# A mixture of experts that runs only the chosen experts, on rows gathered by expert

### What does this kernel compute?

```python
G, E = (4, 8)            # D = 128, H = 512, GK = EK = 2
x = inp.reshape(-1, d)
gw = _topk_gate(x @ wg_group, GK, G)          # softmax of the two highest, else 0
z = _layernorm(x, ln_g, ln_b)
out = zeros_like(x)
for g in range(G):
    iw = _topk_gate(z @ wg_inner[g], EK, E)
    moe = zeros_like(z)
    for e in range(E):
        h = relu(z @ W1[g, e] + b1[g, e])
        moe = moe + iw[:, e:e + 1] * (h @ W2[g, e] + b2[g, e])
    y = _layernorm(z + moe, gln_g[g], gln_b[g])
    out = out + gw[:, g:g + 1] * y
return out.reshape(b, t, d) + inp
```

### What was edited?

Routing is now done once for all 920 tokens, in two halves of four tiles of 128 (the last has 24 rows). Each token has four picks (two groups times two experts), 3,680 pairs in all. TensorE counts the pairs of each expert and ranks each pair with products of one-hot rows; each expert's pairs start at a multiple of 128 rows (an expert without pairs still has one block), which gives at most 60 blocks. `tokens` and `places` hold, for each row of each block, which token it reads and where its result goes. The split tokens are stored in `zrows`. GpSimd gathers 128 rows for a block and scatters its 128 results to `yrows`, where the four results of a token lie side by side. TensorE reads the block's expert number into a register and addresses the weights by it, and turns the gathered rows by transposes; biases enter as products with a one-hot column. At the end `yrows` is loaded with plain loads, and the four results are weighted, summed and normalized in fp32. The weights of all 32 experts are in one tile, of which the LSTM's inputs and first weights use the rear; the tail of the LSTM stage also loads all tokens instead of one tile's.

Cut to its core:

```diff
-        w1 = sb("w1e", [P, 2, NEXP - FIRST_EXPERTS, FH], F16)
-        w2 = sb("w2e", [P, 2, NEXP - FIRST_EXPERTS, HC, P], F16)
+    NH = 2
+    PICKS = 4
+    NBLK = (N * PICKS + NEXP * (P - 1) + NEXP // P) // P
+    EARLY = 6
+    RING = 4
+    NHALF = 2 * (NCH - FIRST_CHUNKS)
+    FRONT = 2 * EARLY
+    zrows = nc.dram_tensor("zrows", [NTOK, 2 * P], F16, kind="Internal").ap()
+    yrows = nc.dram_tensor("yrows", [N * PICKS + NBLK * P, P], F32, kind="Internal").ap()
...
         @block.sync
+            for i in range(NT):
+                n = rows(i)
+                sp.dma_start(yg[0:n, i, :, :].rearrange("p q d -> p (q d)"),
+                             yrows[i * P * PICKS:(i * P + n) * PICKS, :].rearrange("(p q) d -> p (q d)", q=PICKS))\
+                    .then_inc(yg_in[i], 16)
...
         @block.gpsimd
+            pool.wait_ge(z_out, 16 * NH)
+            pool.wait_ge(tokens_done, 1)
+
+            def gather(b):
+                if b >= RING:
+                    pool.wait_ge(zg_turned, b - RING + 1)
+                nc.gpsimd.indirect_dma_start(out=zg[:, b % RING, :, :].rearrange("p k d -> p (k d)"), out_offset=None,
+                                             in_=zrows[:, :],
+                                             in_offset=bass.IndirectOffsetOnAxis(ap=tokens[:, b:b + 1], axis=0))\
+                    .then_inc(zg_in[b % RING], 16)
+
+            def scatter(b):
+                pool.wait_ge(evicted, b + 1)
+                nc.gpsimd.indirect_dma_start(out=yrows[:, :], in_=yb[:, b % RING, :], in_offset=None,
+                                             out_offset=bass.IndirectOffsetOnAxis(ap=places[:, b:b + 1], axis=0))\
+                    .then_inc(y_out[b % RING], 16)
+
+            for b in range(RING - 1):
+                gather(b)
+            for b in range(NBLK):
+                if b + RING - 1 < NBLK:
+                    gather(b + RING - 1)
+                scatter(b)
...
         @block.tensor
+            def up(b):
+                expert[b] = pe.value_load(ids[0:1, b:b + 1], min_val=0, max_val=NEXP - 1)
+                if b >= 3:
+                    pe.wait_ge(hid_low, b - 2)
+                if low_before(b):
+                    pe.wait_ge(chunk_low, low_before(b))
+                pe.wait_ge(zT_done, b + 1)
+                to = pH[b % 3]
                 for c in range(HC):
+                    cut = slice(c * P, (c + 1) * P)
+                    pe.matmul(to[:, cut], b1t[:, cut], chosen_by(b, 0), start=True, stop=False)
                     for wp, zp in TERMS:
-                        mm = pe.matmul(pH[n % DEPTH][:, c * TT:(c + 1) * TT], expert(n)[0][:, wp, c * P:(c + 1) * P],
-                                       zTp[:, u, zp, 0:TT], start=(wp + zp == 0), stop=(zp == 1))
+                        w = ew[:, bass.ds(expert[b], 1), wp, cut].rearrange("p a n -> p (a n)")
+                        mm = pe.matmul(to[:, cut], w, zT[:, b % 3, zp, :], start=False, stop=zp == 1)
                 mm.then_inc(up_ready, 1)
...
+            for b in range(NBLK):
+                if b + 2 < NBLK:
+                    turn(b + 2)
+                if b + 1 < NBLK:
+                    up(b + 1)
+                down(b)
...
         @block.scalar
+            def high(b):
+                act.wait_ge(up_ready, b + 1)
+                if b >= 3:
+                    act.wait_ge(down_ready, b - 2)
+                nc.scalar.activation(hh[:, b % 3, 0, :], pH[b % 3][:, :], ACT.Relu).then_inc(hid_high, 1)
...
         @block.vector
+            for h in range(NH):
+                for i in each(h):
+                    for q in range(PICKS):
+                        k = i * PICKS + q
+                        nc.vector.tensor_scalar(rowhot[:, k, :], iotar[:, :], rowf[:, k:k + 1], None, ALU.is_equal)
+                        ins = nc.vector.tensor_scalar(blkhot[:, k, :], iotab[:, :], blkf[:, k:k + 1], slotv[:, k:k + 1],
+                                                      ALU.is_equal, ALU.mult)
+                ins.then_inc(hots_done, 1)
...
+            def low(b):
+                dve.wait_ge(hid_high, b + 1)
+                nc.vector.scalar_tensor_tensor(out=hh[:, b % 3, 1, :], in0=pH[b % 3][:, :], scalar=0.0,
+                                               in1=hh[:, b % 3, 0, :], op0=ALU.max, op1=ALU.subtract).then_inc(hid_low, 1)
+
+            def evict(b):
+                dve.wait_ge(down_ready, b + 1)
+                if b >= RING:
+                    dve.wait_ge(y_out[b % RING], 16 * (b // RING))
+                nc.vector.tensor_scalar(yb[:, b % RING, :], pO[b % 2][:, 0:P], 1 / (FSCALE * FSCALE), None, ALU.mult)\
+                    .then_inc(evicted, 1)
+
+            low(0)
+            for b in range(NBLK):
+                if b + 1 < NBLK:
+                    low(b + 1)
+                evict(b)
+                if FRONT + b < NHALF:
+                    split_low(FRONT + b)
...
+            blend(0)
+            for i in range(NT):
+                if i + 1 < NT:
+                    blend(i + 1)
+                close(i)
```

More of the change, by code:

```diff
@@ L637, in load_chunk, with chunk_part, lstms @@
     return sp.dma_start(to.rearrange("p (n c d) -> p n c d", n=CH, d=P), src)
[L640 to L648, removed]
+def chunk_part(ew, c, part):
+    n = c // 2 * CH
+    return ew[:, n:n + CH, c % 2 * 2 + part, :]
+def lstms(nc, used, XN, state, hist, hist1, w0, u0, w1, u1, bw, bias, RHS, CNT, masked, first, L, own_states, experts, gbt, small):
     X, Y, Z = range(3)
@@ L1219, in mixture @@
[L1219 to L1230, removed]
+        work = sb("work", [P, 4608])
+        xf = work[:, 0:1024].rearrange("p (t d) -> p t d", d=P)
@@ new lines, in mixture @@
+        lg2 = sb("lg2", [P, NT * NG1, E])
+        cand = sb("cand", [P, NT * NG1, E])
+        top = sb("top", [P, 2, NT * NG1])
+        first = sb("first_e", [P, 2, NT * NG1])
+        gap = sb("gap", [P, NT * NG1])
+        share = sb("share", [P, 2, NT * NG1])
+        hot = sb("hot", [P, 2, NT * NG1, E])
+        hot5 = hot[:, :, :, :].rearrange("p k (t g) e -> p k t g e", g=NG1)
+        share3 = share[:, :, :].rearrange("p k (t g) -> p k t g", g=NG1)
+        gsel = sb("gsel", [P, NT, G])
@@ new lines, in mixture @@
+        blkf = sb("blkf", [P, NT * PICKS])
+        tokens = sb("tokens", [P, NBW], U32)
+        places = sb("places", [P, NBW], U32)
+        placef = sb("placef", [P, 4, NBW])
+        dump = sb("dump", [P, NBW])
+        dumpi = sb("dumpi", [P, NBW], I32)
+        slot = sb("slot", [P, 2, NT * PICKS])
+        slotv = sb("slotv", [P, NT * PICKS])
+        sloti = sb("sloti", [P, NT * PICKS], I32)
+        iota8 = sb("iota8", [P, Q, E])
+        turns = sb("turns", [P, 4 * P])
+        moe = turns[:, :].rearrange("p (u s d) -> p u s d", s=2, d=P)
@@ L1232, in mixture @@
+        banks = [psum(f"bank{k}") for k in range(8)]
+        pA = banks[0:2]
+        pB = banks[2:4]
+        pL, pR, pC, pT = banks[4:8]
+        pH = banks[0:3]
+        pO = banks[3:5]
+        pZ = [banks[5], banks[7]]
+        pM = [banks[3], banks[4]]
+        pG = [banks[0], banks[1], banks[2], banks[6]]
         chunk_in = [sem(f"chunk_in{k}") for k in range(SLOTS)]
@@ L1264, in mixture @@
[L1264 to L1267, removed]
+        sel_done = sem("gsel_done")
+        picked_done = sem("picked_done")
+        chosen_done = sem("chosen_done")
+        counted = sem("counted")
+        nbi_done = sem("nbi_done")
+        ranked = sem("ranked")
+        prod_done = sem("prod_done")
+        posf_done = sem("posf_done")
+        pos_done = sem("pos_done")
+        cut_done = sem("cut_done")
@@ L1283, in mixture @@
+        part_done = sem("part_done")
         res_done = sem("res_done")
-        res_out = sem("res_out")
+        res_out = [sem(f"res_out{k}") for k in range(2)]
         block = ctx.enter_context(nc.Block())
[L1288 to L1305, removed]
+        def rows(i):
+            return LAST if i == NT - 1 else P
+        def tiles(h):
+            return slice(h * HT, (h + 1) * HT)
+        def gates(h):
+            return slice(h * Q, (h + 1) * Q)
+        def low_before(b):
+            last = min(b, NEXP - 1)
+            return 0 if last < FIRST_EXPERTS else 4 * ((last - FIRST_EXPERTS) // CH + 1)
@@ L1307, in _, with half_parts @@
+        def half_parts(h):
+            c, e = FIRST_CHUNKS + h // 2, h % 2
+            return (stage[:, c % SLOTS, e * FH:(e + 1) * FH], chunk_part(ew, c, 0)[:, e, :], chunk_part(ew, c, 1)[:, e, :])
+        NHALF = 2 * (NCH - FIRST_CHUNKS)
+        FRONT = 2 * EARLY
         @block.sync
         def _(sp):
[L1309 to L1315, removed]
@@ L1317, in _, with load @@
-            load(1)
-            for k in range(SLOTS, SPLITS):
-                sp.wait_ge(chunk_low, k - SLOTS + 1)
-                load_chunk(sp, stage, W1, W2, FIRST_CHUNKS + k).then_inc(chunk_in[k % SLOTS], 16)
[L1321 to L1325, removed]
+            def load(k):
```

(170 more changed lines are left out.)

877 lines of the change are left out of this document (458 added, 419 removed).

### What does the profiler show before the change?

How to read it: one execution, slowest core, us unless ns; L and a number is a source line. 1 busy time by engine, 2 the same in 40 slices (tenths; PEclk the granted TensorE clock), 3 DMA queues, 4 the chain that set the end, 5 groups by cost and what they waited for, 6 DMA issues and landing times. The chain is left out here.

```text
span 1448.0 us, 77990 instructions; the slowest of 8 cores (1443.3 to 1448.0 us)
## 1 busy us (share of the span) xinstructions
PE 1246.4 (86%) x32023; PEld 1183.0 (82%) x32023; DVE 1174.2 (81%) x6218; ACT 963.9 (67%) x4679; POOL 121.8 (8%) x356
## 2 busy tenths in 40 slices
PE   4577766588788999979999999999667999999998
PEld 4577655477777899979999999999656999999997
DVE  6588865489766788878888888888769999999998
ACT  4588755466544555545555555555369999999997
POOL 5244300000000000000000000000011111111100
PEclk9799977799999999999999999999879999999999
DMA  8200000233300000000000000000013000000000
GB/s 174 58 7 7 5 2 2 76 97 98 84 4 4 4 5 5 5 4 5 5 5 5 5 5 5 5 5 5 4 46 107 6 6 3 6 7 6 5 3 6
DMA packets 36862, 32.30 MB, mean 22 GB/s; under 512 B 3145, under 2 KB 31255, under 8 KB 36445
## 3 DMA queue, kind: packets, MB, share of 16 engines
q1 hardware_dynamic: 36494, 27.18, 7.4%
HBM read 26.22 MB, written 0.95 MB: 19 GB/s over the span
## 5 line engine op out<-in xcount | busy, mean ns | idle before, releaser
L796 PE MATMUL zX<-hist,u 128*128 128x64 f16 x5376 | 240.6, 195 | 57.2 <-DVE hist L1003 41.0
L1468 ACT ACTIVATE hid<-pH,b1c 128x115 f32<-128x115 f32 x1024 | 272.7, 363 | 14.5 <-PE pH L1396 10.7
L796 PEld LDWEIGHTS zX<-hist,u 128*128 128x128 f16 x5376 | 190.1, 98 | 84.7 <-DVE hist L1003 76.5
L796 PE MATMUL zY<-hist,u 128*128 128x64 f16 x5376 | 233.0, 194 | 0.0
L796 PEld LDWEIGHTS zY<-hist,u 128*128 128x128 f16 x5376 | 190.1, 99 | 0.0
L1645 DVE TENSOR_TENSOR hidp<-hid,hidp 128x460 f16<-128x460 f32 x256 | 160.7, 628 | 8.7 <-ACT hidp L1473 8.3
L796 PE MATMUL zZ<-hist,w 128*128 128x64 f16 x3720 | 147.4, 193 | 0.0
L796 PEld LDWEIGHTS zZ<-hist,w 128*128 128x128 f16 x3720 | 132.7, 98 | 0.0
L1408 PE MATMUL pO<-room,hidp 128*115 128x128 f16 x1728 | 122.5, 220 | 10.5 <-DVE moe L1655 10.5
L796 PE MATMUL zX<-XN,w 128*128 128x64 f16 x2772 | 120.9, 194 | 9.2 <-issue 9.2
L916 ACT ACTIVATE tcZ<-state 128x64 f32<-128x64 f32 x155 | 39.8, 257 | 129.1 <-DVE state L995 129.1
(11 more groups left out here) (229 smaller groups left out, 3289.2 us busy)
## 6 DMA issues: line engine op xcount, KB each, us to landing
stage<-in_L_ffn_W SPq DMA_DIRECT2D x32, 512.0 KB, 4.4
own<-x SPq DMA_DIRECT2D x115, 4.0 KB
room<-in_rows SPq DMA_DIRECT2D x2, 800.0 KB
room<-in_rows SPq DMA_DIRECT2D x4, 384.0 KB
stage<-in_L_attn_W SPq DMA_DIRECT2D x2, 512.0 KB, 6.8
stage<-in_L_attn_U SPq DMA_DIRECT2D x1, 1024.0 KB, 9.8
room<-in_patches SPq DMA_DIRECT2D x1, 612.5 KB
room<-in_rows SPq DMA_DIRECT2D x4, 128.0 KB
```

Of the source, the lines that this page charges most:

```text
L796: return pe.matmul(out, weights, moving, start=start, stop=stop, skip_group_check=True)
L1468: ins = nc.scalar.activation(hid[:, n % DEPTH, c, :], pH[n % DEPTH][:, c * TT:(c + 1) * TT], ACT.Relu, bias=b1c[:, n, c:c + 1])
```

### How long did it take before?

| what | value |
|---|---|
| time, median of 3 (lowest, highest) | 1453.32 us (1451.68, 1453.67) |
| span of the profiled execution, slowest core | 1448.0 us |
| spans of the eight cores | 1443.3 to 1448.0 us |
| TensorE busy | 1246.4 us (86%), 32,023 matmuls |
| VectorE busy | 1174.2 us (81%) |
| ScalarE busy | 963.9 us (67%) |
| GpSimd busy | 121.8 us (8%) |
| mean granted TensorE clock | 0.957 to 0.965 |
| DMA | 32.30 MB, mean 22 GB/s |

### Did it help?

Run time stayed within half a per cent, down by 0.16%.

| | median | lowest, highest | runs |
|---|---|---|---|
| before | 1453.12 us | 1450.84, 1514.69 | 19 |
| after | 1450.33 us | 1448.62, 1475.57 | 19 |

The ratio is 0.9984, 95% interval 0.9976 to 0.9991: faster by 0.16%, or 2.8 us. I had forecast 1312 us, between 1268 and 1356. (A few runs of either kernel, the highest above among them, show one die disturbed; the ratio leaves them out.)

The account below looks back on a forecast made before the run. GpSimd's gathers and scatters were taken to pace the mixture loop: 1051 us before the mixture + 72 routing + 5 first gather + 150 loop + 38 end = 1316, less 5 for overlaps; forecast 1312 us, between 1268 and 1356.

Parts of the forecast that it names:

- That is 1.7 to 1.85 us of TensorE: Mixture loop: TensorE's time for one block of 24 products, five for the biases and two transposes, 1.7 to 1.85 us.
- 1.29 us for 24 products: Steady mixture of the kernel before: one expert's products for a tile of 115 tokens, used to price the new block.
- the 0.66 of the stage's beginning: Granted clock at 1040 to 1080 us, used in pricing the serial routing part at 72 us.
- five for the biases: Mixture loop: five bias products per block, counted with its 24 products and two transposes in 1.7 to 1.85 us.
- sets the pace: 60 x 2.5 = 150 us: Mixture loop: GpSimd's gather and scatter, 1.2 us estimated per issue, 2.4 to 2.6 us a block, 150 us in all.
- 5 us more: Start of the mixture loop: the first gather's time, added once to the sum as 5 us.
- ScalarE and VectorE stay below TensorE: Mixture loop: ScalarE's one pass and short copy, and VectorE's pass, eviction and early split, take less than TensorE.
- The serial part ahead of the loop: Norms, top choices, counting, ranks and one-hot operations: some 55 us of VectorE, 72 us with round trips.
- The end, "38 us": Behind the mixture loop: loads, eight tiles of about 4 us of VectorE and the store, 38 us.
- The way to end slower: Mixture loop: a chain over 4.7 us per block makes it 282 us, kernel near 1455 us; slower had chance 0.04.
- less 5 for overlaps: Whole kernel: 5 us taken off the summed terms of 1316 us because parts overlap.

### Why was the prediction wrong?

**The main cause.** The change does cut TensorE's work as planned, but each of the 60 blocks takes 4.89 us and not the 2.5 that were forecast. 60 x 2.4 = 143 us is more than the whole difference between the 1450.33 us measured and the 1312 forecast; the parts around the loop were a little shorter than forecast. Two limits of nearly the same size lie over each other, so that taking away one of them brings little.

1. TensorE runs the loop at a granted clock of 0.50 to 0.54 on all cores (1.2 GHz), where the kernel before had 1.00 in its steady part. At that clock its own work takes 4.4 us for a block, as cores show that never waited for a gather: 31 products at 0.107 us are 3.3, and the five bias products, whose weights have 64 rows and not 128, cost 0.2 us more each.
2. GpSimd issues each gather behind a scatter that waits for the newest eviction. From the start of that eviction to the transposes of the gathered rows it is, in one block, 0.57 us to the scatter, 0.99 for its issue, 0.31 to the gather, and 2.43 from the gather's issue to the transposes: 4.30 us. TensorE has one block of work to cover that, and less of it the faster it runs.

The edits to one limit and to both show it. With eight idle products in each block the clock was 0.85 to 0.87 over the loop, but the kernel took 1434.6 us. With the scatters issued two blocks later, and nothing else, no gather was waited for, but on at least one core of each execution the clock stayed at 0.50; such cores took 4.39 us for a block and the kernel 1420.5 us, while cores of the same executions whose clock went up took 3.08 us and ended at 1335 us. With the five bias products given 128 rows, and nothing else, the clock rose to 0.78 to 0.83 on all cores, but TensorE waited 51 to 65 us for gathers on each core, and the kernel took 1417.4 us. With the later scatters and the 128 rows, both limits were loosened: 3.00 us for a block on a core at full clock, and 1378.0 us, against 1453.5 for the kernel before in the same runs. That is 72 us off the kernel after, 9 us more than the 30 and 33 us of the two edits alone add up to.

**Point by point.**

- *"That is 1.7 to 1.85 us of TensorE" for a block.* This is the step that failed first: it is 4.4 us on the cores at the low level, and 3.0 on those at the high one. It was taken from a row at full clock, 1.29 us for 24 products, and assumed that the clock would stay there. The prediction had the 0.66 of the stage's beginning before its eyes, used it for the routing, and never asked whether the loop would get out of it. The kernel before was out of it by 1070 us; the kernel after never is, but for single blocks. And five products with weights of 64 rows in each block break the stream. Such a product and three of 128 rows took 0.66 us at the low clock and 0.43 at the high; with 128 rows in all, 0.43 at the low and 0.24 at the high. That is 0.2 us for each of the five bias products, 1 us a block, which the count "five for the biases" priced as plain products.
- By the Trainium skill ("TensorEngine Tiling (Array Packing)", Key Properties), "changing tiling mode (not just tile) drains the TensorE". The trace doesn't say which mode a product runs in, but it agrees in kind: at the low clock the weight unit stood idle for 0.20 us ahead of the weight load of each 64-row product, and the gap went when all had 128.
- *GpSimd "sets the pace: 60 x 2.5 = 150 us".* The price was right: 0.97 to 0.99 us for an issue and 0.27 to 0.31 between two make 2.6 us a block. But the pace was no sum of issues, and this is the second step that failed. It was latency, in an order which puts the newest eviction ahead of the next gather. The prediction gave the landing "5 us more" once, at the start of the loop, and nothing per block. With TensorE's clock up and its bias products at 128 rows, a block still took 4.37 us. That ScalarE and VectorE stay below TensorE was right: 8 to 14 of 40 us busy each in the loop.
- By the Trainium skill ("DMA: Bandwidth & Descriptors", Anatomy of one DMA — SWDGE (gpsimd) path) a DMA of this path takes a fixed 2.0 us or so beside its bytes. The 2.43 us from the gather's issue to the transposes are near that. Others took longer, 3.80 us in one block of the kernel with the 128-row biases (1256.63 to 1260.43 us).
- *The serial part ahead of the loop, "72 us" and "5 us more".* It took 63 us, from 1050.6 to the first transposes at 1113.95. *The end, "38 us".* From the last eviction at 1413.07 to the end at 1448.5 it was 35. Together these terms were 16 us below what was forecast. Between the two lie 299 us, where the loop was put at 150.
- *The way to end slower: a chain "of register load, gather and scatter" over 4.7 us would end "near 1455 us".* This is close to what happened in size, 4.89 us and 1450, and half of it in kind: gather and scatter are the chain, but the register load has a smaller part. With fixed expert numbers in its place the kernel took 1430.4 us, 20 less. The clock isn't in this case at all. By the prediction's own terms a loop of 282 us gives 1448, less 5 for overlaps, and not 1455; and the sum of the forecast itself gives 1311, not 1312. I had hung the case on a number that no row bore out and gave it 4 in 100, so that it came near in size is luck.

The 4.30 us don't by themselves make a floor of 4.4 us per block, as I had taken it before the runs. A gather has the work of one block to land in, so two blocks take at least one block of TensorE's work and one chain: (3.0 + 4.3)/2 = 3.7 us at full clock. With the clock mostly up it was 4.37 with the 128-row biases and 4.73 with the eight idle products. Longer landings, such as the 3.80 us, and the stretches of low clock can fill the difference; how much each has is not measured.

**What stays open.** Why a core is left at one level or the other with the same program. The 64-row products have a part in it, since with 128 rows alone the clock rose on every core, and without waits for gathers too no core of the profiled execution stayed low throughout. But in the kernels with later scatters and 64 rows some cores ran at full clock for nearly the whole loop. And the two kernels with 128 rows ran on another chip than the four other edits, so that a difference between chips in how many cores stay low is not ruled out; the kernel before took 1452.1 us on the one and 1453.5 on the other. A row of the kernel before may stand beside this: in the first tile of its mixture TensorE waited between its products, busy for 6.4 of 10 us, and had the full clock (core 2; busy and counts of PE, PEld, DVE, ACT, POOL, then clock, DMA share, GB/s):

```profile
1080.00:1090.00 10.00, 6.37 (x98) 5.60 (x98) 9.96 (x24) 9.90 (x27) 0.01 (x1) 1.00 0.79 221
```

I tried no version with the 64-row products moved out of the stream or left out.

### What carries over to other kernels?

When a stage's work shrinks, price what is left at the clock that the new stage will have, not at that of the dense stage it replaces, and look for what breaks TensorE's stream: waits, register loads, products with fewer weight rows than their neighbours. When one queue issues both loads and stores, write down what each load stands behind: a load behind a store that waits for the newest result turns latency into pace, and here moving the stores two blocks later in the queue cost nothing. When an edit to one of two suspected limits brings little, don't drop it before it has been tried together with the other: here 30 and 33 us alone became 72 together, and only together did most cores keep the full clock.

### What was not expected of the hardware?

- Two cores of one execution held two clock levels for as long as the loop ran, with one and the same program: 411 matmuls in 40 us at 1.00, 281 at 0.50, and the core at 0.50 was the one with TensorE shown busy for all 40 us, the other for 38. The Trainium skill ("TensorE: Matmul & The Clock Gate", What's actually happening) says that "the default state is throttled, and activity releases the throttle"; on the core at 0.50 the trace shows no release: TensorE is shown busy throughout from 1150 to 1350 us, and the clock is 0.50 from 1110 to 1390.
- A product with 64 weight rows among products with 128 costs 0.2 us more than one with 128, both at 0.5 (with three others 0.66 against 0.43) and at full clock (0.43 against 0.24). Zero rows that filled its weights up to 128 took the cost away.
- An indirect DMA of 128 rows occupied GpSimd for 0.97 to 0.99 us in the median, whether it gathered rows of 512 bytes or scattered them.
